# A graph network of four layers on 8 cores: the first eight maxima of the second group found in the first slot loop, and a zero matrix of 128 columns

## The chip, the cores and the metric

The kernel runs on the 8 cores of one Trainium2 chip. Each core works on 8 of 64 graphs, and nothing is exchanged between the cores. The time is the device time of the slowest core, in microseconds (us); the time of a kernel is the median of its runs.

## The reference, cut to what matters

A graph has 256 nodes with 128 features and a sparse, non-negative 256x256 adjacency matrix: about 9 of a row's entries are not zero. Four layers follow each other, each in the form `x = x + layer(relu(layernorm(x)), adj)`. Layer 0 is a graph convolution, layer 1 an attention in hyperbolic space over all pairs of nodes. Layer 3 is four small layers of matrix products with the adjacency normalised by rows and by columns. Layer 2 makes a message for every pair of neighbours:

```python
m_j = einsum('bnd,do->bno', node_features, W1[:D])
m_i = einsum('bnd,do->bno', node_features, W1[D:])
pre = m_j[:, None, :, :] + m_i[:, :, None, :] + b1
msg = gelu(_layernorm(pre, g1, be1), approximate=False)
agg = einsum('bijo,bij->bio', msg, adjacency)
updated = _layernorm(concatenate([node_features, agg], -1) @ W2 + b2, g2, be2)
```

Pairs whose adjacency is zero add nothing, so the kernel makes messages for the non-zero entries only. For this it must find, for each of the rows, the largest entries and their places.

## The kernel before, in words

A core's 8 graphs are two groups of 4 (`GB`). Nodes lie on partitions, so a group is 8 units (`UNITS`) of 128 nodes. `HALF` is 4 units. The program is the same sequence on each of the engines TensorE (PE), VectorE (DVE), ScalarE (ACT), GpSimd (POOL) and SyncE (SP, which issues all DMAs): layer 0 of group 0, `mix(a=0, z_=1)`, `slots(0)`, `mix(a=1, g=0)`, `slots(1)`, `mix(g=1)`. In `mix`, `a` names the group whose layer 1 is made, `z_` the one whose layer 0 is made beside it and `g` the one whose layer 3 is made beside it. The second mix thus makes layer 1 of group 1 beside layer 3 of group 0. Each engine runs its own list of instructions in the order in which it is written; the lists are tied together by semaphores, each a counter that one engine raises and another waits for. So the order of work on an engine is fixed by hand.

**Finding the neighbours.** Eight maxima of each row are found at a time: `maxima` (L1297 to L1301) is one instruction per unit over 128x256 entries, L1300, and a drain. `their_places` (L1303 to L1309) finds their column numbers, one match load and one search per unit (L1306), copies the values (L1307), drains and casts the places (L1309). `cross_out` (L1311 to L1314) overwrites the entries found, so that the next round finds the next eight (L1313). There are three rounds, up to 24 neighbours in a row. `slot_places(a, r)` files a round in `value` and `index`, and behind the last fills the table of the overflow and raises `index_ready` (L1323). In the second mix VectorE does the first round (`maxima`, `slot_places(a, 0)`) between clipping four matrices (L1589) and the multiplications `weights` (L1593), `log_ratio` (L1597) and `coefficients` (L1602), each four instructions over 128x512. The `cross_out` of this round follows them; then come `tangents` (L1604 to L1637), whose eight first products (L1610) read TensorE's support products `support` (L2249), followed by L1614, L1621, L1624 and L1625, and then rounds two and three.

**What TensorE does beside it.** In the second mix it goes through six layer-3 items (L2113 to L2115), the four support products, six more items, then `turn_index` (L2286), which waits for `index_ready`, `gather_overflow` (L2271), the last four items, and the start of the slots. A layer-3 item waits for GpSimd's subtractions (L632) of what ScalarE has copied from PSUM; GpSimd takes the power of layer 1 (L697), which waits for VectorE's `norm2_ready` (L1637), between its items 7 and 8.

**The slot loop.** `slots(g)` makes the messages of one neighbour of every node per step. Steps 0 to 9 (`BASE`) always run, and step 10 follows in either branch of a test on the number of slots needed; with this data all engines take the branch `Else`. In a step VectorE takes two statistics in PSUM (L1362), normalises the step before (L1370, two halves of four), takes the variances (L1366), which release GpSimd's power (L546) whose result the next normalisation needs, and writes two one-hot matrices (`pick`, L1351), for which a row of indices has come by DMA. ScalarE seeds PSUM (L818), squares (L827) and applies GELU (L864); TensorE gathers (L1904), adds a shift (L1947) and sums up (L1927; for step 8, the overflow, L1914 and L1934). Steps with a branch are written as `with dve.If_cmp(reg, BASE, "IS_GT")` ... `with dve.Else()`, which is one test and jump on each engine.

**The start of the second mix on VectorE.** `first_features`, `needed_slots`, a clamp (L1704), then `update_stats` (L1522), which waits for TensorE's update products of group 0.

**The zero matrix.** `zero16` is 128x512 zeros in bf16, reset by GpSimd at the start. Products with it open and close sums in PSUM banks: `zero16[:, 0:P]` as weights, all 512 columns streamed (L1942, L2025, L2321, L2334).

## Time and profile before

| what | us |
|---|---|
| median of 3 runs (lowest, highest) | 507.81 (503.4, 510.4) |
| the profiled execution's own time | 507.55 |
| its span, core 0 | 505.7 |
| spans of the other cores | 498.6 to 503.6 |
| busy on core 0: PE, DVE, ACT, POOL | 369.4, 368.1, 272.0, 225.1 |

The profile is of one execution, on the core that ended last. Times in it count from the first instruction. A timeline row gives start, duration, engine, line, operation, what is written and read with shapes, the number of instructions, and in brackets the idle time before it with who ended it. In the page's chain of waits, PE has 41% of the span and DVE 37%; L1306 stands there with 3%, L1300 and L1313 with 2% each. PE, DVE and the others run through the two mixes at 208 to 352 us and through the slot loops at 154 to 208 and 362 to 421 us.

### The profile page before, as it was taken

What the parts mean: (1) busy time and instruction counts of PE and PEld (TensorE: products, weight loads), DVE (VectorE), ACT (ScalarE), POOL (GpSimd) and SP (SyncE); (2) the same over time, 40 slices, a digit from 0 to 9 for tenths busy, and PEclk for the clock granted to TensorE, in tenths of its full rate; (3) what the DMA queues carried; (4) which work ended last, traced back from release to release, by engine and by line L of the source; (5) the groups of instructions that cost most, each with busy time, mean ns of one, the idle gap of its engine ahead of it and who ended that gap; (6) DMA issues with size and microseconds to landing.
All of it is one profiled execution on the core that took longest, in us unless ns stands there. A gap on an engine that the chain in (4) does not pass through costs nothing.

```text
span 505.7 us, 8623 instructions; the slowest of 8 cores (498.6 to 505.7 us)
## 1 busy us (share of the span) xinstructions
PE 369.4 (73%) x2801; PEld 322.6 (64%) x2819; DVE 368.1 (73%) x1210; ACT 272.0 (54%) x727; POOL 225.1 (45%) x193
## 2 busy tenths in 40 slices
PE   1624574468376998958376498799789987599997
PEld 1424232367355998854165497699669977489996
DVE  1287899998989886778999999972789643962111
ACT  4632685757146856459375733213578536676531
POOL 6004054402444984615658545125179752592210
PEclk9955556779569999977678799959989989589999
DMA  6694000010002110000000000010522000000001
GB/s 136 68 249 115 2 1 0 1 48 1 0 1 86 64 43 7 3 1 1 0 0 1 1 1 3 0 49 19 155 62 65 18 8 2 2 0 1 1 1 43
DMA packets 20878, 15.90 MB, mean 31 GB/s; under 512 B 3984, under 2 KB 17936, under 8 KB 20816
## 3 DMA queue, kind: packets, MB, share of 16 engines
q1 hardware_dynamic: 20816, 15.16, 12.1%
q8 instruction: 28, 0.46, 0.4%
q14 instruction: 34, 0.28, 0.2%
HBM read 13.97 MB, written 1.18 MB: 30 GB/s over the span
## 4 chain that ended last, share of the span: by engine, by line
PE 41%; DVE 37%; DVEq 6%; issue 5%; DMA 3%; SPq 3%; ACT 3%; POOL 2%; ACTq 0%
PE n_bank_d L1927 7%; PE n_bank_b L1904 3%; DVE v_top_at L1306 3%; PE n_bank_c L1904 3%; DMA all_W<-in_L_gnn_W 3%; PE n_bank_d L2114 3%; PE n_bank_d L2113 3%; PE n_bank_d L2115 3%; DVE v_adj L1313 2%; PE n_bank_b L2231 2%; DVE v_top L1300 2%; PE n_bank_a L1947 2%; PE n_bank_c L2113 2%; DVE v_diff L1585 2%; PE n_bank_d L1934 2%
## 5 line engine op out<-in xcount | busy, mean ns | idle before, releaser
L546 POOL TENSOR_TENSOR v_prstd<-v_pvar,all_neg_half 128x8 f32<-128x8 f32 x22 | 38.9, 1769 | 41.5 <-DVE v_pvar L1366 41.5
L632 POOL TENSOR_TENSOR v_sd_low<-v_sd_whole,v_sd 128x512 fp32r<-128x512 f32 x16 | 22.9, 1433 | 47.8 <-ACT v_sd L804 47.8
L2113 PE MATMUL n_bank_c<-all_l_w,v_fT 128*128 128x256 f32 x112 | 40.6, 362 | 3.5 <-POOL v_fT_low L632 3.5
L540 POOL TENSOR_TENSOR v_diag<-v_value,all_ident 128x512 f32<-128x512 f32 x40 | 41.0, 1044 | 0.8 <-PE n_bank_d L1934 0.7
L1762 DVE TENSOR_TENSOR v_sd_low<-v_sd_whole,v_sd 128x512 fp32r<-128x512 f32 x16 | 14.5, 914 | 36.7 <-ACT v_sd L804 36.7
L1927 PE MATMUL n_bank_d<-v_diag,v_msg 128*128 128x128 f32 x320 | 39.8, 278 | 0.0
L803 ACT ACTIVATE v_sd_whole<-n_bank_c 128x512 f32<-128x512 f32 x32 | 19.1, 598 | 36.8 <-PE n_bank_c L2115 36.3
L864 ACT ACTIVATE v_msg<-n_bank_a 128x512 f32<-128x512 f32 x44 | 25.3, 592 | 24.3 <-PE n_bank_a L1947 20.4
L1927 PEld LDWEIGHTS n_bank_d<-v_diag,v_msg 128*128 128x128 f32 x320 | 37.6, 192 | 0.4
L632 POOL TENSOR_TENSOR v_fT_low<-v_fT_whole,v_fT 128x256 fp32r<-128x256 f32 (+1 forms) x26 | 22.5, 865 | 27.7 <-ACT v_fT L812 27.5
L2115 PE MATMUL n_bank_c<-all_l_w,v_fT_low 128*128 128x256 f32 x112 | 33.6, 300 | 0.0
L2114 PE MATMUL n_bank_c<-v_l_w_low,v_fT 128*128 128x256 f32 x112 | 33.5, 299 | 0.0
L1370 DVE SCALAR_TENSOR_TENSOR n_bank_a<-n_bank_b,v_prstd,all_bc_L_gnn_g 128x128 f32<-128x128 f32 x96 | 26.0, 351 | 4.7 <-POOL v_prstd L546 4.7
L2231 PE MATMUL n_bank_b<-v_hT 128*128 128x256 f32 x32 | 17.5, 643 | 13.1 <-DVE v_pair L1577 13.1
L1904 PEld LDWEIGHTS n_bank_b<-v_parts,v_onehot 128*128 128x128 f16 x384 | 23.9, 100 | 3.6 <-ACT n_bank_b L818 1.6
L1904 PE MATMUL n_bank_b<-v_parts,v_onehot 128*128 128x128 f16 x384 | 26.0, 224 | 0.2 <-ACT n_bank_b L818 0.2
L2114 PEld LDWEIGHTS n_bank_c<-v_l_w_low,v_fT 128*128 128x128 f32 x112 | 23.5, 210 | 1.2
L1947 PE MATMUL n_bank_a<-v_be_part,all_ones 128*128 128x512 bf16 x44 | 17.1, 392 | 9.6 <-DVE n_bank_a L1370 9.6
L2113 PEld LDWEIGHTS n_bank_c<-all_l_w,v_fT 128*128 128x128 f32 x112 | 23.7, 211 | 0.1
L1370 DVE SCALAR_TENSOR_TENSOR n_bank_a<-n_bank_c,v_prstd,all_bc_L_gnn_g 128x128 f32<-128x128 f32 x80 | 21.7, 351 | 2.5 <-POOL v_prstd L546 1.6
L2115 PEld LDWEIGHTS n_bank_c<-all_l_w,v_fT_low 128*128 128x128 f32 x112 | 23.3, 208 | 0.0
L811 ACT ACTIVATE v_fT_whole<-n_bank_d,all_l_c 128x256 f32<-128x256 f32 x24 | 11.4, 477 | 21.7 <-PE n_bank_d L2115 21.7
(366 smaller groups left out, 1307.6 us busy)
## 6 DMA issues: line engine op xcount, KB each, us to landing
v_spread<-slot_rows SPq DMA_DIRECT2D x20, 256.0 KB, 3.2
v_adj<-in_adj SPq DMA_DIRECT2D x8, 256.0 KB, 5.5
v_adj_l<-in_adj SPq DMA_DIRECT2D x8, 256.0 KB, 3.6
v_ring<-in_x SPq DMA_DIRECT2D x2, 512.0 KB, 9.7
out_x<-v_xout SPq DMA_DIRECT2D x8, 128.0 KB, 1.9
v_wu<-in_L_gnn_wu SPq DMA_DIRECT2D x4, 192.0 KB, 2.9
v_spread<-over_rows SPq DMA_DIRECT2D x2, 256.0 KB, 3.2
all_W<-in_L_gnn_W SPq DMA_DIRECT2D x2, 128.0 KB, 13.2
```

Source lines behind the costliest of these rows:

```text
L540: nc.gpsimd.tensor_tensor(diag[step % 2][:, some], value[:, some, rank:rank + 1].broadcast_to((P, HALF, D)), ident[:].rearrange("p (a d) - ...
L546: nc.gpsimd.tensor_tensor(prstd[:, step % 2], pvar[:], minus_half, ALU.pow).then_inc(sem["prstd_ready"], 1)
L632: return nc.gpsimd.tensor_tensor(low, whole, high, ALU.subtract)
L864: nc.scalar.activation(msg[par][:, units(half_)], ps_z[:, units(half_)], ACT.Gelu).then_inc(sem["msg_ready"], 1)
L1370: return v.scalar_tensor_tensor(z[:, u], ps_m[par][:, u], prstd[:, par, u:u + 1], bc["L2_gnn_g1"][:], ALU.mult, ALU.mult)
L1904: ins = nc.tensor.matmul(ps_m[par][:, u], onehot[:, par, k, u * P:(u + 1) * P], parts[:, u // NB * NB + k, t], start=False, stop=False, sk ...
L1927: ins = nc.tensor.matmul(ps_agg[:, u // NB, (u % NB) * P:(u % NB + 1) * P], msg[par][:, u], diag[par][:, u], start=False, stop=False, skip ...
L1947: nc.tensor.matmul(ps_z[:, units(half_)], keep["ones16"][:], be1_part[:].rearrange("p (a d) -> p a d", a=1).broadcast_to((P, HALF, D)), st ...
L2113: nc.tensor.matmul(acc, weights[0], moving[0], start=start, stop=False, skip_group_check=True)
L2114: nc.tensor.matmul(acc, weights[0], moving[1], start=False, stop=False, skip_group_check=True)
L2115: return nc.tensor.matmul(acc, weights[1], moving[0], start=False, stop=stop, skip_group_check=True)
L2231: nc.tensor.matmul(acc, hT[:, b, kj * P:(kj + 1) * P], hT[:, b], start=True, stop=False)
```

## The change

VectorE gets two new tiles, `next_top` and `next_top_at`. In `slots(0)` one maximum over a unit of the second group's adjacency (`first_maximum`) stands between the statistics and the normalisation of each of the steps 1 to 8. Behind the ten base steps, ahead of the branch, come a drain and the places of the first four units; the other four stand in the second mix ahead of `update_stats`. Where the second mix had `maxima` and `slot_places(a, 0)`, `keep_first` now copies values and places; `cross_out` there reads `next_top`. The zero matrix has 128 columns, and the products that stream 512 of its columns read the 128 four times by a broadcast view.

```diff
-        zero16 = plan.sb("zero16", [P, 4 * P], BF16)
+        zero16 = plan.sb("zero16", [P, P], BF16)
...
+        next_top = plan.sb("next_top", [P, UNITS, 8])
+        next_top_at = plan.sb("next_top_at", [P, UNITS, 8], U32)
...
+        zeros = zero16[:].rearrange("p (a d) -> p a d", a=1).broadcast_to((P, HALF, D))
...
+            def first_maximum(a, u):
+                v.max(next_top[:, u], adj[a][:, u])
+
+            def first_places(a, some):
+                for u in some:
+                    v.max_index(next_top_at[:, u], next_top[:, u], adj[a][:, u])
+
+            def keep_first(a):
+
+                v.tensor_copy(value[:, :, 0:EIGHT], next_top[:])
+                dve.drain()
+                v.tensor_copy(index[:, :, 0:EIGHT], next_top_at[:])
...
-            def cross_out(a):
+            def cross_out(a, found=top):
                 for u in range(UNITS):
-                    v.match_replace(adj[a][:, u], top[:, u], adj[a][:, u], LOWEST)
+                    v.match_replace(adj[a][:, u], found[:, u], adj[a][:, u], LOWEST)
                 dve.drain()
...
                     message_stats(par, 1).then_inc(sem["stats_done"], 1)
+                    if g + 1 < GROUPS and 1 <= step <= UNITS:
+                        first_maximum(g + 1, step - 1)
                     if step:
                         normalise(step - 1, 0)
...
                 for step in range(BASE):
                     dve_step(step, picks=step + 1 < BASE)
+                if g + 1 < GROUPS:
+                    dve.drain()
+                    first_places(g + 1, range(HALF))
                 def pairs(first):
...
                 if l3 and l1:
+                    first_places(a, range(HALF, UNITS))
                     update_stats((0, 1))
...
                     if l3:
-                        maxima(a)
-                        slot_places(a, 0)
+                        keep_first(a)
                         for b in range(GB):
                             weights(b)
...
                 if l1 and l3:
-                    cross_out(a)
+                    cross_out(a, next_top)
...
-                    nc.tensor.matmul(bank_d[:, b], zero16[:, 0:P], zero16[:], start=True, stop=False, skip_group_check=True)
+                    nc.tensor.matmul(bank_d[:, b].rearrange("p (a d) -> p a d", a=HALF), zero16[:], zeros, start=True, stop=False, skip_group_check=True)
```

The other four products with `zero16` change in the same way.

## Rows read from the trace of the kernel before

**Rows 1.** List of cores: span and mean granted TensorE clock

```profile
core 0: 505.7 us, clock 0.838
...
core 7: 503.6 us, clock 0.831
```

**Rows 2.** Chain that ended last, 268 to 362 us: start us, us, what

```profile
276.05 2.62 DVE v_top L1300 x8
278.75 3.26 DVE v_top_at L1306 x9
```

**Rows 3.** Timeline of TensorE, 312 to 362 us: start, us, engine, line, what

```profile
314.37 0.47 PE L2113 MATMUL n_bank_c<-all_l_w,v_fT 128*128 128x256 f32 x1 [2.44 <-POOL v_fT_low L632]
...
327.16 1.01 PE L2286 MATMUL n_bank_b<-v_ident,v_index 128*32 128x128 bf16 x8 [3.73 <-DVEq L1323]
328.10 7.04 PE L2271 MATMUL n_bank_a<-v_over_tab,v_owner 128*128 128x30 f32 x32
```

**Rows 4.** VectorE's queue, the drains of L1308: ns min/median/max, starts

```profile
L1308 DVEq DRAIN  x6: 2450/2451/2452, 58.0 to 323.9; - x6
```

**Rows 5.** Timeline of VectorE, 282 to 291 us

```profile
282.28 4.09 DVE L1593 TENSOR_TENSOR v_gate<-v_pair,v_gate 128x512 f32<-128x512 f32 x4
286.29 5.21 DVE L1597 TENSOR_TENSOR v_diff<-v_diff,v_pair 128x512 f32<-128x512 f32 x4
```

**Rows 6.** Timeline of TensorE, 292 to 298 us

```profile
292.80 1.13 PE L2249 MATMUL n_bank_b<-v_h,v_pair 128*128 128x129 f32 x8
...
295.61 2.02 PE L2249 MATMUL n_bank_a<-v_h,v_pair 128*128 128x129 f32 x16
```

**Rows 7.** Timelines of VectorE and GpSimd, 301 to 306 us

```profile
301.15 0.22 DVE L1614 SCALAR_TENSOR_TENSOR v_s_alpha<-v_s_dot,n_bank_b 128x2 f32<-128x2 f32 x2
...
305.43 0.70 DVE L1625 TENSOR_TENSOR v_s_hu<-v_s_ka,v_s_p 128x8 f32<-128x8 f32 x1
...
305.37 0.75 POOL L632 TENSOR_TENSOR v_fT_low<-v_fT_whole,v_fT 128x256 fp32r<-128x256 f32 x1
```

**Rows 8.** Timeline of all engines, one step of the first slot loop

```profile
172.68 1.80 POOL L546 TENSOR_TENSOR v_prstd<-v_pvar,all_neg_half 128x8 f32<-128x8 f32 x1 [0.33 <-DVE v_pvar L1366]
...
173.29 0.76 DVE L1362 BATCH_NORM_STATS2 v_pstats<-n_bank_c 128x6 f32<-128x256 f32 x2
...
174.52 2.17 DVE L1370 SCALAR_TENSOR_TENSOR n_bank_a<-n_bank_b,v_prstd,all_bc_L_gnn_g 128x128 f32<-128x128 f32 x8 [0.46 <-POOL v_prstd L546]
```

**Rows 9.** Timeline of VectorE and the chain, step 1 of the first slot loop

```profile
157.91 2.15 DVE L1370 SCALAR_TENSOR_TENSOR n_bank_a<-n_bank_b,v_prstd,all_bc_L_gnn_g 128x128 f32<-128x128 f32 x8
...
157.32 0.67 DVE v_pstats L1362 x2
```

**Rows 10.** Timeline of all engines, the branch behind the first base loop

```profile
196.02 0.16 DVE L1366 TENSOR_SCALAR v_pvar<-v_pstats 128x8 f32<-128x8 f32 x1
...
196.69 0.58 ACT L864 ACTIVATE v_msg<-n_bank_a 128x512 f32<-128x512 f32 x1
...
198.49 0.76 DVE L1362 BATCH_NORM_STATS2 v_pstats<-n_bank_b 128x6 f32<-128x256 f32 x2 [2.30 <-PE n_bank_b L1904]
199.16 0.60 ACT L864 ACTIVATE v_msg<-n_bank_a 128x512 f32<-128x512 f32 x1 [1.90 <-issue]
```

**Rows 11.** Timeline of VectorE, the update's addition in the second mix

```profile
216.53 1.23 DVE L1522 TENSOR_TENSOR v_upd<-n_bank_d,all_bc_L_gnn_b 128x1024 f32<-128x1024 f32 x1 [2.31 <-PE n_bank_d L2177]
```

**Rows 12.** Windows (us, busy by engine, PEclk, DMA, GB/s) and TensorE, first mix

```profile
327.00:335.00 8.00, 7.84 (x40) 7.68 (x42) 7.05 (x28) 2.78 (x6) 1.95 (x2) 0.50 0.27 71
335.00:352.00 17.00, 17.00 (x125) 16.84 (x127) 6.88 (x26) 3.63 (x8) 5.33 (x4) 0.86 0.01 3
...
119.58 3.65 PE L2271 MATMUL n_bank_a<-v_over_tab,v_owner 128*128 128x30 f32 x32
```

**Rows 13.** Timelines of VectorE and GpSimd, second round's maxima, 310 to 314 us

```profile
310.54 2.70 DVE L1300 MAX8 v_top<-v_adj 128x8 f32<-128x256 f32 x8
...
310.71 1.65 POOL L697 TENSOR_TENSOR v_s_norm<-v_s_norm2c,v_half 128x8 f32<-128x8 f32 x1 [4.59 <-DVE v_s_norm2c L1637]
```

More of the change, by code:

```diff
@@ L2024, in slots @@
                 for b in range(2):
-                    ins = nc.tensor.matmul(bank_d[:, b], zero16[:, 0:P], zero16[:], start=False, stop=True, skip_group_check=True)
+                    ins = nc.tensor.matmul(bank_d[:, b].rearrange("p (a d) -> p a d", a=HALF), zero16[:], zeros, start=False, stop=True, skip_group_check=True)
                 ins.then_inc(sem["agg_done"], 1)
@@ L2319, in start_slots @@
                         for c in range(2):
-                            ins = nc.tensor.matmul(ps_m[par][:, c * HALF:(c + 1) * HALF], zero16[:, 0:P], zero16[:],
+                            ins = nc.tensor.matmul(ps_m[par][:, c * HALF:(c + 1) * HALF], zero16[:], zeros,
                                                    start=True, stop=False, skip_group_check=True)
@@ L2332, in start_slots @@
                     for c in range(2):
-                        nc.tensor.matmul(ps_z[:, units(c)], zero16[:, 0:P], zero16[:], start=True, stop=False, skip_group_check=True)
+                        nc.tensor.matmul(ps_z[:, units(c)], zero16[:], zeros, start=True, stop=False, skip_group_check=True)
                 if l3:
```

## The prediction

> **What bounds the kernel now.** I read the list of cores first. Core 0 ends last with a span of 505.7 us; the execution took 507.55 us, so 1.85 us lie around the span. The median of the three runs is 507.81 us, 0.26 us above that, and I sum against 507.55. Core 7 is next with 503.6 us, 2.1 us behind [rows 1]; this will matter for the clock.
>
> Then the chain of waits over the second mix stage, where the change takes work out. The chain runs through VectorE, and two of its pieces are the eight maxima of the second group's first round, 276.05 to 278.67 us, and their eight places, 278.75 to 282.01 us [rows 2]. So the removed work lies on the path that sets the end. Where does it hand over? The timeline of TensorE shows it: TensorE sits idle for 3.73 us until VectorE's last drain of the third round (L1323), turns the indices at 327.16 us, and then gathers the overflow [rows 3]. After that TensorE works nearly without a gap up to the second slot loop. Whatever VectorE gains at 327 us, up to 3.73 us plus what TensorE itself gains, passes on.
>
> **What is removed.** Eight maxima take 2.62 us on the chain (2.70 from the first start to the last end) and eight places with their match loads 3.26 us [rows 2, 13]. The stage goes from the first maximum near 276.0 to the two small copies that stay; the multiplications of the weights follow at 282.28 us [rows 2, 5]. The copies (about 0.36 us, from 281.92) stay, so 5.9 us leave VectorE here.
>
> How much of 5.9 us arrives? The weights now start near 276.4. Three sets of four products over 512 elements follow: weights (4.09 us), log ratios (5.21 us) and coefficients [rows 5]. Even with all three at 5.21 us the last coefficient is there at 276.4 + 15.6 = 292.0 us. That is before TensorE is ready: it works on layer-3 items until about 292.6 and began the support products at 292.80 [rows 6]. So here TensorE takes over as the bound. Its 32 products then run back to back. The last 16 took 2.02 us [rows 6]; all 32 take about 3.9, from 292.6 to 296.5, instead of ending at 297.6. VectorE's eight dot products have been done for three images by then; the last two take 0.5 us, and the step behind them (L1614), at 301.15 us now [rows 7], comes at 297.0. That is 4.1 us, not 5.9: 1.8 us are lost to TensorE's order of work.
>
> Behind it VectorE is dense up to 327 us. Between 301.4 and 306.1 it is slowed by GpSimd: a 128x8 product (L1625) takes 0.70 us beside a GpSimd subtraction that begins at 305.37 and lasts 0.75, and both end within 0.01 us of each other [rows 7]. With VectorE 4.1 us early and GpSimd (fed by TensorE through ScalarE) only 1.2 us early, the overlaps shift. At least nothing vanishes, at most what GpSimd worked there, some 1.5 us (two such subtractions). A new overlap is likely beside a lost one, so I take 0.6 us. The index is ready 4.7 us earlier (4.1 to 5.6).
>
> What is late next at 327? TensorE, but not by much: its layer-3 items end at about 323.4 (327.16 less 3.73). They start 1.2 us earlier behind the support products, and the 2.44 us wait at 314.37 for GpSimd [rows 3] goes, because GpSimd stood there behind a power (L697) that waits for VectorE at 310.5, now at about 306. That gives 323.4 - 1.2 - 2.4 = 319.8 us against an index at 322.4. VectorE still sets the hand-over, with some 2.6 us of TensorE idle ahead of it instead of 3.73. The whole 4.7 us passes.
>
> **What is added in the slot loop.** One maximum in each of steps 1 to 8. In a regular step VectorE's variance releases GpSimd's power of 1.80 us (172.68), VectorE does the one-hots and two statistics, sits idle 0.46 us and normalises at 174.52 [rows 8]. This ring of VectorE and GpSimd sets the step of 4.15 us. A maximum behind the statistics occupies VectorE for some 0.34 us (2.70/8 [rows 13]), from about 174.0 to 174.4, inside the 0.46: cost 0 in steps 2 to 7, with 0.1 us to spare; without this cover it is 0.34 each. In step 8 both engines wait for TensorE's extra products, 0. Step 1 is different: the statistics are followed at once by the normalisation at 157.91, with no idle time between them, since the one-hots had waited for the first DMA, and its statistics are on the chain [rows 9]: +0.33 us. Bounds of the eight: 0.33 to 2.7 us.
>
> Then a drain and four places at the end of the base loop, before the branch. VectorE is idle 2.30 us there, put down to TensorE, and four places need 1.6 us, so they look free. But TensorE's first half of that gather was done near 197.3, and the statistics began at 198.49. They come 2.47 us after the START of the variance at 196.02; ScalarE, with another kind of work, goes on at 199.16, 2.47 us after the start of its last GELU at 196.69, and the profile names no releaser ("issue") [rows 10]. I read this as the price of the branch, the same on both engines, counted from the last instruction issued. What stands ahead of the branch is then not hidden by it, unless the sequencer runs ahead. It does: the drain behind the places and their copy lasts 2.45 us [rows 4] of the 3.4 us that 17 instructions take, so those were issued in about 0.9 us, 0.055 us each. The drain (0.15) and eight instructions (0.45) delay the branch by 0.6 us; the places then run during the branch. I take +0.6; bounds 0 (the wait is TensorE's) and 1.8 (no running ahead). Who waits: the normalisation of step 9, then TensorE, which is idle there.
>
> A rule on each side. The Trainium skill, Advanced Engine Details and Errata, Control Flow Timing, gives a compare and branch as about 108 ns; by that page the 2.3 us are a wait for work and the places cost nothing, so the sum would be 0.6 us lower. The Trainium skill, Runtime: NRT & Kernel Launch, Instruction fetch mechanics, says a taken branch out of the fetched pages waits for a transfer of its target. The two equal delays above side with the second.
>
> The other four places (1.6 us) stand before the update's statistics, where VectorE is idle 2.31 us for TensorE [rows 11]: cost 0, with 0.7 to spare; 1.6 if the cover is gone.
>
> **What only moves or shrinks.** The keep of value and index costs the same two copies. The zero matrix: the products still stream 512 columns, one 128-column block repeated; GpSimd's reset of it gets shorter at the start, where nobody waits for it. Cost 0; no row shows both forms in use here, so I keep 0 to 0.5 us for the 20 products together. No queue of DMAs is touched; no wait is added.
>
> **Sum.** -4.7 + 0.33 + 0.6 = -3.8 us: 507.55 - 3.8 = 503.8 us.
>
> **Rivals.**
> B, the clock stays up. After the 3.73 us of idle TensorE ran at a granted clock of 0.50 (1.2 GHz) [rows 12], and gathered the overflow in 7.04 us; in the first mix, at 2.4 GHz, the same 32 products took 3.65 us [rows 3, 12]. The mean of 0.86 over 335 to 352 us [rows 12] is 4.8 us at half speed, so the low stretch goes from 327.2 to about 339.8, and would be 6.3 us shorter at full speed. For it: the idle shrinks. Against it: 2.6 us remain, close to what precedes the fall now. If core 0 alone is spared, core 7 ends last: 503.6 + 1.85 - 3.8 = 501.6; both spared, 497.5.
> C, slower: the maxima hold GpSimd's power as well as VectorE, so each costs twice, 0.34 on either engine of the ring: 8 x 0.68 = 5.4 us more, 507.55 - 4.7 + 5.4 + 0.6 = 508.9. It decides from 0.5 us per maximum on. Against it: in round two eight maxima run from 310.54 beside GpSimd's power at 310.71, which takes 1.65 us, no more than alone [rows 13].
> D, the branch waits for the places to be done: +1.8 in place of 0.6: 505.0.
> E, the saved time is absorbed: a GpSimd overlap or a late TensorE item holds the index where it is. All cost, no gain: 508.5. Against it: 3.73 us of idle.
>
> **How the numbers follow.** Forecast 0.55, B 0.15 (0.10 at 501.6, 0.05 at 497.5), C 0.05, D 0.15, E 0.10. The three runs of before spread over 7 us, so every case carries a us or two of its own. Range 499.0 to 507.8: it holds the forecast and D with all bounds and the larger part of B, and leaves out C, E and both cores spared. A measurement of this kernel can tell about 2% (10 us) from no change: faster needs under 497.7, slower over 518. Faster 0.08, same 0.90, slower 0.02.
>
> **What would show it.** Right: steps 2 to 7 still 4.15 us; the statistics after the branch about 3.07 us behind the variance's start; the weights directly behind the owners and clips; the support products back to back; the wait of 2.44 us gone; the index about 4.7 us earlier against the clips; a TensorE idle of 2 to 3 us before it. Wrong: a step of 4.5 us or a power over 1.9 us (C); a gap of 4.2 us at the branch (D); TensorE waiting for no VectorE at the index (E); 32 overflow products in 3.7 us (B).

## The result and the profile after

The changed kernel takes 504.81 us (median), the kernel before, timed beside it, 506.74 us. Some executions of either kernel fall into a slower state at a lower clock; without them the ratio is 0.9952, 95% interval 0.993 to 0.9973: 2.4 us faster, between 1.4 and 3.5. Its profiled execution took 504.43 us; the slowest core is now core 3.

The list of cores (span and mean granted clock of TensorE):

```profile
core 0: 497.7 us, clock 0.832
...
core 3: 502.6 us, clock 0.830
```

All rows of the changed kernel below are of core 3. First the timeline of VectorE in step 1 of the first slot loop and at the branch behind it (start us, us, engine, line, operation, idle time before it and its releaser):

```profile
154.93 0.76 DVE L1378 BATCH_NORM_STATS2 v_pstats<-n_bank_c 128x6 f32<-128x256 f32 x2
155.61 0.41 DVE L1307 MAX8 v_next_top<-v_adj 128x8 f32<-128x256 f32 x1
155.93 2.15 DVE L1386 SCALAR_TENSOR_TENSOR n_bank_a<-n_bank_b,v_prstd,all_bc_L_gnn_g 128x128 f32<-128x128 f32 x8
...
194.71 0.16 DVE L1382 TENSOR_SCALAR v_pvar<-v_pstats 128x8 f32<-128x8 f32 x1
194.96 0.09 DVE L1311 MATCH_VALUE_LOAD v_next_top_at<-v_next_top,v_adj 128x8 f32 x1
...
196.22 0.42 DVE L1311 FIND_INDEX8 v_next_top_at<-v_next_top,v_adj 128x8 uint32<-128x256 f32 x1
198.06 0.76 DVE L1378 BATCH_NORM_STATS2 v_pstats<-n_bank_b 128x6 f32<-128x256 f32 x2 [1.42 <-PE n_bank_b L1925]
```

The maximum stands between statistics and normalisation with no idle time beside it. At the branch, statistics come 3.35 us behind the variance's start on this core and 3.47 on the mean of eight; before it was 2.47 [rows 10]. The four places are over at 196.64 us, so work alone does not fill the gap.

The second mix on VectorE:

```profile
256.63 0.69 DVE L1592 TENSOR_TENSOR v_rowT_low<-v_adjT,v_rowT_high 128x512 fp32r<-128x512 f32 x1 [0.44 <-issue]
257.24 5.76 DVE L1606 TENSOR_TENSOR v_diff<-v_pair 128x512 f32<-128x512 f32 x4
...
268.63 3.21 DVE L1266 TENSOR_SCALAR v_owner<-n_bank_b,v_node_of 128x256 f32<-128x256 f32 x8
271.77 1.42 DVE L1610 TENSOR_SCALAR v_diff<-v_diff 128x512 f32<-128x512 f32 x4
273.11 1.31 DVE L1315 COPY v_value<-v_next_top 128x64 f32<-128x64 f32 x1
274.49 1.17 DVE L1317 CAST v_index<-v_next_top_at 128x64 bf16<-128x64 uint32 x1
...
294.99 0.29 DVE L1631 SCALAR_TENSOR_TENSOR v_hn<-n_bank_b,v_h 128x128 f32<-128x128 f32 x1 [7.81 <-PE n_bank_b L2270]
...
298.25 0.22 DVE L1635 SCALAR_TENSOR_TENSOR v_s_alpha<-v_s_dot,n_bank_b 128x2 f32<-128x2 f32 x2
```

The maxima and places are gone between the clips (L1610) and the products. VectorE is through so early that it waits 7.81 us for TensorE at the dot products. L1635 (which was L1614 [rows 7]) comes 29.6 us behind the owners (L1266), where it was 32.8. The first row holds a stall of 0.44 us that was not there before; more of it below.

TensorE in the same stretch and at the hand-over of the index, and windows over both (us, busy by engine, PEclk, DMA share, GB/s):

```profile
285.89 0.61 PE L2156 MATMUL n_bank_c<-all_l_bias,all_ones 128*128 128x512 bf16 x1 [6.67 <-POOL v_fT_low L635]
...
293.89 1.95 PE L2270 MATMUL n_bank_b<-v_h,v_pair 128*128 128x129 f32 x16
295.68 1.95 PE L2270 MATMUL n_bank_a<-v_h,v_pair 128*128 128x129 f32 x16
...
324.20 0.61 PE L2307 MATMUL n_bank_b<-v_ident,v_index 128*32 128x128 bf16 x8 [3.31 <-DVEq L1339]
324.74 6.11 PE L2292 MATMUL n_bank_a<-v_over_tab,v_owner 128*128 128x30 f32 x32
```

```profile
286.00:294.00 8.00, 8.00 (x45) 7.73 (x45) 1.18 (x5) 3.01 (x6) 4.27 (x5) 0.65 0.00 0
294.00:300.00 6.00, 6.00 (x54) 5.96 (x53) 3.64 (x29) 1.54 (x4) 1.50 (x2) 1.00 0.01 3
...
324.50:331.00 6.50, 6.50 (x40) 6.38 (x37) 5.73 (x22) 2.63 (x6) 1.95 (x2) 0.60 0.15 48
...
324.20:358.60 34.40, 32.59 (x233) 30.20 (x234) 22.04 (x74) 13.96 (x33) 9.05 (x6) 0.85 0.23 71
```

The same stretch of the kernel before, core 0, from the index to the second slot loop:

```profile
327.16:362.69 35.53, 33.57 (x231) 31.25 (x234) 20.94 (x73) 13.95 (x33) 9.08 (x6) 0.82 0.23 69
```

The support products run back to back. TensorE's layer-3 items ahead of them begin only when GpSimd's subtraction (L635) is done, and run at a granted clock of 0.65. On this core the overflow gather takes 6.11 us instead of 7.04 [rows 3], as the clock falls to half partway through it. On cores 2 and 5 it takes 7.04 us as before, and yet they reach the second loop as soon behind the index as the others (34.2 to 34.5 us on all eight). What is shorter is the whole time at the lower clock up to the second loop, twice one less the granted clock, times the length: 10.2 us on all eight cores here, 10.2 to 13.5 before (11.9 on the mean).

Where did 2.4 us come from? The table gives the means over the eight cores of each profiled execution, each the difference of two starts in VectorE's or TensorE's timeline: from the first loop's first statistics (L1378) to the update's addition (L1542), to the owners (L1266), to L1635, to the second loop's zero product (L1963), and the sum of the four. "Gap" is the time from variance to statistics at the branch. Each row is one execution: the changed kernel taken twice differs by up to 0.5 us in a column, and the seven kernels with nothing ahead of the branch have gaps of 2.47 to 2.63 us.

```
                              loop 1 +   update to  owners    L1635 to
                       gap    update     owners     to L1635  loop 2    sum
before                 2.47   61.71      52.61      32.80     61.12    208.23
changed                3.47   63.31      53.35      29.23     60.29    206.17
changed, second time   3.45   63.00      53.82      28.92     60.35    206.09
zero matrix alone      2.63   61.71      52.51      32.79     61.10    208.10
added work alone       3.38   62.79      53.84      31.40     60.29    208.32
removed work alone     2.51   61.89      52.29      29.05     60.52    203.75
all moved              2.53   61.82      51.89      28.99     60.33    203.04
places in step 8       2.50   62.59      52.01      28.91     60.37    203.88
eight places           4.21   64.68      52.95      29.33     60.37    207.32
drain only             3.15   64.71      53.27      29.00     60.31    207.28
two maxima             3.40   63.52      52.07      29.10     60.52    205.21
round two early        3.46   63.94      53.57      29.45     52.74    199.70
both moves             2.53   61.89      52.23      28.93     54.57    197.61
before, rd. two early  2.55   61.87      52.30      39.55     54.09    207.81
```

Of the changed kernel: +1.6 in the first loop, +0.7 up to the owners, -3.6 in the stretch that lost the work, -0.8 behind it: -2.1 us.

### The profile page after: what moved, and what is told of

Same layout as the page of the kernel before. It is cut to its first block, busy times and chain, and to the rows that moved or that the text cites. A ratio compares the mean times of both kernels' runs of the same rounds, so it can differ in the third digit from the quotient of the medians.

```text
span 502.6 us, 8641 instructions; the slowest of 8 cores (495.2 to 502.6 us)
## 1 busy us (share of the span) xinstructions
PE 373.6 (74%) x2819; PEld 325.7 (65%) x2819; DVE 363.6 (72%) x1210; ACT 272.2 (54%) x727; POOL 223.2 (44%) x193
## 4 chain that ended last, share of the span: by engine, by line
PE 45%; DVE 31%; issue 6%; ACT 5%; DVEq 4%; DMA 4%; POOL 3%; SPq 2%; ACTq 0%
PE n_bank_d L1948 6%; PE n_bank_b L1925 4%; PE n_bank_d L2134 3%; PE n_bank_d L2135 3%; PE n_bank_d L2136 3%; PE n_bank_c L1925 3%; DMA all_W<-in_L_gnn_W 3%; DVE v_top_at L1322 3%; PE n_bank_b L2252 2%; DVE v_adj L1329 2%; PE n_bank_a L1968 2%; PE n_bank_d L1955 2%; PE n_bank_c L2134 2%; PE n_bank_c L2136 2%; PE n_bank_c L2135 2%
## 5 line engine op out<-in xcount | busy, mean ns | idle before, releaser
L635 POOL TENSOR_TENSOR v_sd_low<-v_sd_whole,v_sd 128x512 fp32r<-128x512 f32 x16 | 21.6, 1348 | 48.0 <-ACT v_sd L807 48.0
L867 ACT ACTIVATE v_msg<-n_bank_a 128x512 f32<-128x512 f32 x44 | 25.7, 593 | 25.4 <-PE n_bank_a L1968 21.1
L635 POOL TENSOR_TENSOR v_fT_low<-v_fT_whole,v_fT 128x256 fp32r<-128x256 f32 (+1 forms) x26 | 20.8, 802 | 29.3 <-ACT v_fT L815 29.3
L1925 PE MATMUL n_bank_b<-v_parts,v_onehot 128*128 128x128 f16 x384 | 27.1, 229 | 0.2 <-ACT n_bank_b L821 0.2
L1925 PEld LDWEIGHTS n_bank_b<-v_parts,v_onehot 128*128 128x128 f16 x384 | 24.9, 103 | 3.6 <-ACT n_bank_b L821 1.2
L2134 PEld LDWEIGHTS n_bank_c<-all_l_w,v_fT 128*128 128x128 f32 x112 | 23.8, 212 | 0.1
```

What stands on the lines that cost most here:

```text
L635: return nc.gpsimd.tensor_tensor(low, whole, high, ALU.subtract)
L867: nc.scalar.activation(msg[par][:, units(half_)], ps_z[:, units(half_)], ACT.Gelu).then_inc(sem["msg_ready"], 1)
L1925: ins = nc.tensor.matmul(ps_m[par][:, u], onehot[:, par, k, u * P:(u + 1) * P], parts[:, u // NB * NB + k, t], start=False, stop=False, sk ...
L2134: nc.tensor.matmul(acc, weights[0], moving[0], start=start, stop=False, skip_group_check=True)
```

## The experiments

Kernels were timed in three sets, each against its own runs of the kernel before: the first four below; then the places in step 8, the eight places, the second round early and both moves; then the drain only, the two maxima, the changed kernel again and the kernel before with the second round early. Where an expectation counts the runs, the fourth is "all of the added loop work moved" and the seventh "the second round early".

**The added work alone.** The changed kernel, with the old first round kept in the mix:

```diff
                     if l3:
-                        keep_first(a)
+                        maxima(a)
+                        slot_places(a, 0)
...
-                    cross_out(a, next_top)
+                    cross_out(a)
```

> The changed kernel, but the old first round (eight maxima, eight places) is back in the second mix stage and its results are the ones used; the early ones are computed and thrown away. So this is the kernel before plus all that the change adds. My account from the two traces: 0.33 us in step 1, 0 in steps 2 to 8, 0.9 to 1.2 us at the branch: 1.3 to 1.5 us over the kernel before, first statistics of the first loop to the start of the second mix 57.1 us against 55.7. My prediction's sum for this side: +0.93. Rival D (the branch waits for the places): +2.1, statistics 4.3 us behind the variance's start. Rival (the cost is zero and the gain was simply smaller than thought): 0 +- 0.5.

Measured: 505.21 us, ratio 0.9957 (0.9926 to 0.9988), so not slower than before. The branch is where I put it (gap 3.38 us, 61.71 to 62.79), and up to the owners 1.2 us are lost too. But the stretch to L1635, with the same work as before, is 1.4 us shorter. No theory had this. Two engines trade places there. VectorE and GpSimd of this kernel:

```profile
271.90 1.42 DVE L1610 TENSOR_SCALAR v_diff<-v_diff 128x512 f32<-128x512 f32 x4
273.24 2.70 DVE L1303 MAX8 v_top<-v_adj 128x8 f32<-128x256 f32 x8
279.55 2.49 DVE L1614 TENSOR_TENSOR v_gate<-v_pair,v_gate 128x512 f32<-128x512 f32 x4
...
281.95 2.49 DVE L1618 TENSOR_TENSOR v_diff<-v_diff,v_pair 128x512 f32<-128x512 f32 x4
284.36 2.49 DVE L1623 SCALAR_TENSOR_TENSOR v_pair<-v_diff,v_gate 128x512 f32<-128x512 f32 x4
...
271.86 2.60 POOL L635 TENSOR_TENSOR v_colA_low<-v_adj_l,v_colA_high 128x512 fp32r<-128x512 f32 x1
...
283.49 4.48 POOL L635 TENSOR_TENSOR v_sd_low<-v_sd_whole,v_sd 128x512 fp32r<-128x512 f32 x1 [7.09 <-ACT v_sd L807]
```

And VectorE and GpSimd of the kernel before at the same operations:

```profile
271.47 4.58 DVE L1589 TENSOR_SCALAR v_diff<-v_diff 128x512 f32<-128x512 f32 x4
...
272.87 1.47 POOL L632 TENSOR_TENSOR v_colA_low<-v_adj_l,v_colA_high 128x512 fp32r<-128x512 f32 x1
```

Four clips take 1.42 us or 4.58, and GpSimd's subtraction beside them is long where they are short (2.60 against 1.47 us). Of the three sets of four products behind them the first (L1614) runs here with no GpSimd work beside it, in 2.49 us; before it overlapped with a subtraction and took 4.09 [rows 5]. The second and the third also take 2.49 us here (the second took 5.21 [rows 5]), and the subtraction that begins at 283.49, beside them, takes 4.48 us where the one in its place takes 1.8 in the changed kernel. It ends 1.1 us behind the last of them, about what one takes alone (1.26). One engine works and the other stands. The long subtraction has its price: TensorE's support products begin 27.0 us behind the owners on the mean of the cores, 24.6 before. The Trainium skill, GPSIMD Engine Reference, Specifications, says that GpSimd shares its SBUF interfaces with VectorE, and that instructions with two SBUF inputs or in a two-port mode contend; these rows agree. So the kernel before paid for the first round together with slow clips and products, and which engine is slow is settled by who comes first.

**The removed work alone.** The changed kernel without the loop's maxima and without places; VectorE's start fills two tables once:

```diff
-                    if g + 1 < GROUPS and 1 <= step <= UNITS:
-                        first_maximum(g + 1, step - 1)
...
-                if g + 1 < GROUPS:
-                    dve.drain()
-                    first_places(g + 1, range(HALF))
...
-                    first_places(a, range(HALF, UNITS))
...
+            v.memset(next_top[:], 1.0)
+            v.memset(next_top_at[:], 0)
```

> The changed kernel without the eight maxima and eight places of the second group's first round: two tables filled once with constants (1.0 and 0) stand in their place, so the second group's first eight slots name node 0 with weight 1 and its first round is left out altogether. This is the kernel before less all that the change takes out. My account: the gain of the second mix is about 3.6 us at the step behind the dot products (L1635, 29.6 us after the owners on most cores against 32.8), 0 between it and the index, and 0.5 to 0.8 at the index's hand-over, so 4.0 +- 0.7 us under the kernel before. My prediction's sum for this side: -4.7. Rival E (the time is absorbed at the index): 0 to -1.5. If the pieces add up, this and the run with the cost alone differ from the kernel before by amounts whose sum is what the changed kernel differs by (-2.4). All gathers of the first eight slots of group 2 read one row; if that changes their loop, its steps (4.15 us) show it and the time is compared up to the second loop only.

Measured: 499.86 us, ratio 0.9854 (0.9821 to 0.9887), that is -7.4 us (-5.7 to -9.1). Up to the second loop it is -4.5 us, within the account, with -3.8 of it in the stretch to L1635 and -0.6 behind it. The rest of the total is in the second loop (57.2 us against 57.9) and behind it, where the constants make other data; it is no pure measure. The pieces do not add: the two halves make +0.1 and -4.5 us up to the second loop, and the changed kernel, which is both, -2.1, so that it gains 2.3 us less than they do. The table says where. From the owners to L1635 the halves gain 1.4 and 3.75 us, the changed kernel 3.6: in all three VectorE is early and waits for TensorE at the dot products (6.4 to 7.9 us), so the second gain has nothing left to shorten (1.6 us). Behind L1635 the halves gain 0.8 and 0.6 us, and the changed kernel 0.8, not 1.4 (0.6 us). The rest is 0.3 us more in the first loop and 0.2 less up to the owners.

**The zero matrix alone.** The kernel before with this edit of the change only, and the broadcast view in the products that read it:

```diff
-        zero16 = plan.sb("zero16", [P, 4 * P], BF16)
+        zero16 = plan.sb("zero16", [P, P], BF16)
...
```

> The kernel before with the zero matrix of 128 columns alone. 0 +- 0.5 us against the kernel before, the zero products as long as before. If the repeated 128-column block were slower to stream than a plain 512-column row, up to +0.5.

Measured: 506.57 us, ratio 0.9998 (0.9971 to 1.0026). A pair of zero products takes 0.59 to 0.61 us in either form. It costs nothing.

**All of the added loop work moved.** No maximum in step 1 and nothing between the last variance and the branch:

```diff
+                    if g + 1 < GROUPS and step == UNITS:
+                        first_maximum(g + 1, UNITS - 2)
+                        first_maximum(g + 1, UNITS - 1)
+                        first_places(g + 1, range(2))
                     dve.wait_ge(sem["gathered"], (gathers + step) * 2 + 1)
...
-                    if g + 1 < GROUPS and 1 <= step <= UNITS:
-                        first_maximum(g + 1, step - 1)
+                    if g + 1 < GROUPS and 2 <= step < UNITS:
+                        first_maximum(g + 1, step - 2)
...
+                    if g + 1 < GROUPS and step == UNITS:
+                        first_places(g + 1, range(2, HALF))
                     variances(step)
...
-                if g + 1 < GROUPS:
-                    dve.drain()
-                    first_places(g + 1, range(HALF))
```

> The changed kernel with its added work moved: no maximum in step 1, six maxima in steps 2 to 7, the last two and two places ahead of step 8's first wait, two places behind its normalisations, and nothing between the last variance and the branch (no drain, no places). Account from the traces: step 1 gives back 0.33, the branch 0.9 to 1.2 (statistics again 2.47 us behind the variance's start), step 8 takes it if its 2.4 us of waiting hide it: 1.2 us under the changed kernel, 3.6 under the kernel before. Rival (the 1.4 us longer first loop came from something else, such as code that lies elsewhere or a step that is late anyway): no difference from the changed kernel, and still 3.4 us behind the variance's start. Rival (step 8 has no room): step 8 longer than 6.6 us by up to 1.3.

Measured: 502.7 us, ratio 0.9876 (0.9826 to 0.9925): -6.3 us, against -3.6 expected. The gap is 2.53 us, step 8 takes 6.61 us as before, and the first part of the table is back at 61.82. But the stretch to the owners is 1.5 us shorter than in the changed kernel too, with the same code there. The added work alone has this loss as well (53.84 us), and the removed work alone has not (52.29), so it comes with the added work and is no part of the 2.3 us above.

**The places in step 8.** Only the drain and the four places leave the branch:

```diff
+                    if g + 1 < GROUPS and step == UNITS:
+                        first_places(g + 1, range(HALF))
                     dve.wait_ge(sem["gathered"], (gathers + step) * 2 + 1)
...
-                if g + 1 < GROUPS:
-                    dve.drain()
-                    first_places(g + 1, range(HALF))
```

> The changed kernel with the drain and the four places taken away from the branch and put ahead of step 8's first wait, where VectorE waits 1.2 to 1.6 us for a gather; the maxima stay in steps 1 to 8. Theory 'the branch costs': 0.9 us come back at the branch (statistics 2.45 us behind the variance's start, as in the run with all of it moved, not 3.35), and the stage up to the second mix is 56.2 to 56.4 us, 0.33 above the kernel before. Because TensorE then idles 0.9 us less there, its low stretches fall as in the kernel before: the update-to-owners stretch is 52.0 to 52.6 us instead of 53.35. Expected: 504.5 less 1 to 3, close to the run with all of it moved, 0.3 us above it. Rival 'step 1 costs': the whole difference between the changed kernel and the one with all of it moved comes from step 1; then this run stays within 0.5 us of the changed kernel.

Measured: 503.53 us, ratio 0.9889 (0.9828 to 0.995). The gap is 2.50 us and the stretch to the owners 52.01 us, as expected, but not for the reason that I gave. The first part of the table is still 0.9 us longer than before (62.59), all of it in steps 1 to 3 (4.64, 4.35 and 4.32 us on the mean, 4.07, 4.16 and 4.16 before). The expectation put this down to TensorE's idle time at the branch. VectorE of this kernel, core 3, at the place of the stall:

```profile
255.36 0.42 DVE L1589 CAST v_colA_high<-v_adj_l 128x512 fp32r<-128x512 f32 x1
255.85 0.69 DVE L1591 TENSOR_TENSOR v_rowT_low<-v_adjT,v_rowT_high 128x512 fp32r<-128x512 f32 x1
256.46 4.68 DVE L1605 TENSOR_TENSOR v_diff<-v_pair 128x512 f32<-128x512 f32 x4
```

GpSimd of this kernel, and then GpSimd of the changed kernel:

```profile
257.32 1.57 POOL L635 TENSOR_TENSOR v_sd_low<-v_sd_whole,v_sd 128x512 fp32r<-128x512 f32 x1 [10.86 <-ACT v_sd L807]
```

```profile
257.74 1.33 POOL L635 TENSOR_TENSOR v_sd_low<-v_sd_whole,v_sd 128x512 fp32r<-128x512 f32 x1 [10.86 <-ACT v_sd L807]
```

Without the stall of 0.44 us (the ordinary step between the two rows is 0.07), VectorE has 0.86 us before GpSimd starts, and its four differences take 4.68 us; with it 0.50 us, and they take 5.76. It is so on every core of every kernel: 5.76 to 5.78 us on the cores with the stall, 4.67 to 4.69 on those without. The stall and the 1.1 us that it sets off make 1.5 us up to the owners. The stall has no releaser in the profile. It is on all 8 cores of one kernel or on none, always at this one line (L1592, L1591 in one kernel), and goes by kernel like this:

```
stall at v_rowT_low, update to owners 52.95 to 53.84 us: changed (both times),
  added work alone, eight places, drain only, round two early
none there, 51.89 to 52.61 us: before, zero matrix alone, removed work alone,
  all moved, places in step 8, two maxima, both moves, before with round two early
```

What the first list shares is the number of VectorE's instructions ahead of the line: 25 more than in the kernel before (8 maxima, the drain, 8 places as two instructions each). The two moved kernels and "both moves" have 24 more, "two maxima" 31, the others none or nearly none. One drain less, and the stall is not there. Counted in VectorE's records, drains and other instructions of the sequencer included, the row with the stall has exactly 945 others ahead of it in all five kernels of the first list.

The kernel before has such a stall too (0.45 us at another line, L1245), and a third place tests the count. Behind the second loop the changed kernel has executed as many VectorE instructions as the kernel before, 25 more and 25 fewer, and both have a stall of 0.45 us there at the same row (L1156, now L1159). The kernel before on core 0, and then "all moved" on core 3:

```profile
431.07 0.76 DVE L1156 BATCH_NORM_STATS2 v_mv<-v_ring 128x6 f32<-128x256 f32 x2 [0.45 <-issue]
```

```profile
419.42 0.76 DVE L1159 BATCH_NORM_STATS2 v_mv<-v_ring 128x6 f32<-128x256 f32 x2
```

The row has 1451 records ahead of it in every kernel with this stall, 1450 in the two moved kernels and "both moves", and 1428, 1476 and 1457 in "removed work alone", "added work alone" and "two maxima"; none of these six has the stall. So the place goes with the count of instructions. That the sequencer waits for its instructions there is my reading; the traces show the places and the counts, not the cause.

**Eight places ahead of the branch.**

```diff
-                    first_places(g + 1, range(HALF))
+                    first_places(g + 1, range(UNITS))
...
-                    first_places(a, range(HALF, UNITS))
```

> The changed kernel with all eight places ahead of the branch and none before the update's statistics. The places take 3.26 us in all, 1.6 more than now. Theory 'the branch is counted from when its sequencer gets there, and it runs ahead of the work': the eight further instructions cost 8 x 0.055 = 0.45 us, but VectorE's own work (0.16 variance + 3.3 places) then ends after the branch is taken, so the statistics come at about 3.6 to 3.8 us behind the variance's start. Theory D 'the branch waits for the work': 3.35 + 1.65 = 5.0 us. Update side: unchanged or 0.5 less where its idle time was short. If TensorE's longer idle time at the branch also brings a low stretch of its clock forward, the whole is 1 to 2 us above the changed kernel, else 0.3.

Measured: 505.64 us, ratio 0.9975 (0.9942 to 1.0008). The gap is 4.21 us: above the first theory's 3.6 to 3.8, below D's 5.0. VectorE of core 1:

```profile
194.02 0.16 DVE L1382 TENSOR_SCALAR v_pvar<-v_pstats 128x8 f32<-128x8 f32 x1
...
197.11 0.42 DVE L1311 FIND_INDEX8 v_next_top_at<-v_next_top,v_adj 128x8 uint32<-128x256 f32 x1
198.06 0.76 DVE L1378 BATCH_NORM_STATS2 v_pstats<-n_bank_b 128x6 f32<-128x256 f32 x2 [0.52 <-issue]
```

The last place ends at 197.53 and the statistics follow 0.53 us later. If the branch began only when the places were done, some 2.3 us would lie between [rows 10]. D is wrong; the branch runs beside the places, at least in part. But the gap is not a plain count of issues either: from four to eight places it grows by 0.74 us, 0.09 for each instruction, and VectorE still idles ahead of the statistics. The update side did not get shorter: the update's addition comes 6.51 us behind L1500, a small step early in the second mix (5.94 in the changed kernel), with a second stall of 0.40 us at L1228 on all cores.

**The drain only.** The drain stays ahead of the branch, all eight places stand before the update's statistics:

```diff
                 if g + 1 < GROUPS:
                     dve.drain()
-                    first_places(g + 1, range(HALF))
...
-                    first_places(a, range(HALF, UNITS))
+                    first_places(a, range(UNITS))
```

> The changed kernel with the drain kept ahead of the branch and no places there; all eight places stand before the update's statistics. Line through the two runs that have places there (four: 3.47 us from the variance's start to the statistics, eight: 4.21; 0.74 for eight instructions, 0.09 each): a drain alone gives 3.47 - 0.74 = 2.73 us, 0.26 over the kernel before. If the branch counted from the end of the work instead (0.16 variance, drain), it would be 2.5. If the drain itself is what holds the branch (it lets the sequencer on only when VectorE is empty), 3.3 or more. At the update the four further places take 1.6 us; on the cores with 1.9 us of idle time left they cost nothing, on those with 0.3 us 1.3. Whole: 0 to 1.5 us under the changed kernel.

Measured: 506.83 us, ratio 0.9954 (0.9917 to 0.999). The gap is 3.15 us on the mean of the cores. VectorE of core 3:

```profile
191.40 0.16 DVE L1382 TENSOR_SCALAR v_pvar<-v_pstats 128x8 f32<-128x8 f32 x1
194.48 0.76 DVE L1378 BATCH_NORM_STATS2 v_pstats<-n_bank_b 128x6 f32<-128x256 f32 x2 [2.92 <-PE n_bank_b L1924]
```

My line gave 2.73 and missed. So the drain alone costs 0.68 us (3.15 - 2.47; 0.5 to 0.7 against the kernels with nothing there) and the eight instructions of four places 0.32 (3.47 - 3.15), 0.04 each. The eight behind them cost 0.74, more than twice as much; why stays open, as no run here shows how far the sequencer can run ahead. The four further places cost 0.6 us at the update (6.52 us behind L1500, 5.94 in the changed kernel). The rest of the longer first part, some 1.1 us, lies in the first steps of the loop, which differ from core to core (4.3 to 5.1 us for step 1 by the medians), so that this run settles the gap and not the total.

**Two maxima in a step.**

```diff
                         first_maximum(g + 1, step - 1)
+                        if 2 <= step <= 7:
+                            v.max(top[:, step - 1], adj[g + 1][:, step - 1])
```

> The changed kernel with a second maximum (of a unit whose result is thrown away) in each of steps 2 to 7. My prediction's slack: 0.46 us of idle time in a step, of which one maximum takes 0.34 and leaves 0.12; two take 0.68, so each of the six steps is 0.2 us longer (4.37 instead of 4.15) and the stage 1.3. Rival C (a maximum also holds GpSimd's power): a step of 4.15 + 0.2 + 0.34 or more. Rival (the ring of the two engines has more room than the 0.46 shows): 4.15 us still.

Measured: 502.01 us, ratio 0.9896 (0.9861 to 0.9931). A step takes 4.25 us (4.15 with one maximum or none), so the room of a step is 0.57 us and not 0.46, and C is out: GpSimd's power beside two maxima (170.59 and 170.92 us on core 3) is as long as ever:

```profile
169.29 1.80 POOL L549 TENSOR_TENSOR v_prstd<-v_pvar,all_neg_half 128x8 f32<-128x8 f32 x1 [0.43 <-DVE v_pvar L1382]
...
170.59 0.40 DVE L1307 MAX8 v_next_top<-v_adj 128x8 f32<-128x256 f32 x1
170.92 0.40 DVE L1415 MAX8 v_top<-v_adj 128x8 f32<-128x256 f32 x1
```

The kernel with more work is 2.4 us faster than the changed one (0.9896 against 0.9944 in the same set, the intervals overlapping a little): 1.3 to 1.8 us up to the owners, where its stall has moved away, and 1.7 to 1.9 in the second loop (56.91 us against 58.85 and 58.60), whose code is the same. The maxima were not added to move the stall; that it is gone with six more instructions agrees with the count above. The rest of the difference, in the second loop, is not explained.

**The changed kernel a second time.**

> The changed kernel as it is, beside the other runs of this call, so that they are compared on one chip. 504.5 +- 1.5 us, 2.4 under the kernel before, the mean span of the eight cores 1.9 under.

Measured: 504.68 us, ratio 0.9944 (0.9915 to 0.9972). The stall, the gap and the sum of the table are the same again.

**The second round early.** VectorE's 7.81 us of idle time ahead of the dot products are filled:

```diff
                 if l1 and l3:
                     cross_out(a, next_top)
+                    maxima(a)
+                    slot_places(a, 1)
...
-                    for r in range(1, RANKED // EIGHT):
-                        if r > 1:
-                            cross_out(a)
-                        maxima(a)
-                        slot_places(a, r)
+                    cross_out(a)
+                    maxima(a)
+                    slot_places(a, 2)
```

> The changed kernel with the second round's maxima and places (6.4 us with the copies) moved from behind the tangents to directly behind the first crossing-out, where VectorE idles 6.6 to 7.8 us for TensorE's support products. If that idle time covers them, the step behind the dot products stays (29.6 us after the owners) and the index comes 6.4 us earlier; TensorE idles 3.2 us ahead of the index now, so 3.2 us of it pass on and TensorE's layer-3 items set the hand-over: 3 to 3.5 us under the changed kernel. Rival (port): VectorE's work beside GpSimd's subtractions holds these up, as they feed TensorE (one took 4.48 us instead of 1.78 in the run with the cost alone), and the support products start up to 2.7 us later: 0.5 to 1 us under the changed kernel or none.

Measured: 499.15 us, ratio 0.9846 (0.9792 to 0.99): 5.4 us under the changed kernel, more than expected. VectorE and then TensorE of core 0:

```profile
289.87 2.71 DVE L1303 MAX8 v_top<-v_adj 128x8 f32<-128x256 f32 x8
...
297.60 0.29 DVE L1631 SCALAR_TENSOR_TENSOR v_hn<-n_bank_b,v_h 128x128 f32<-128x128 f32 x1 [1.32 <-PE n_bank_b L2270]
```

```profile
323.40:331.00 7.60, 7.60 (x70) 7.44 (x70) 7.15 (x25) 2.61 (x5) 1.19 (x2) 1.00 0.24 78
331.00:342.00 11.00, 11.00 (x95) 10.93 (x94) 6.12 (x21) 2.71 (x6) 4.92 (x4) 1.00 0.01 2
```

The dot products still wait 1.32 us for TensorE, so 6.4 us of work were free. TensorE has no idle time ahead of the index any more, and its clock stays at 1.00 through the gather, which takes 3.76 us (4.29 on core 5, the only one where it falls within the gather). The index is 3.4 us earlier on the mean of the cores; behind it another 4.2 us come with the higher clock. That is rival B, reached in another way.

**The same move on the kernel before.** The edit of the last run, with `cross_out(a)` in place of the first line.

> The kernel before with the second round alone moved ahead of the dot products, as in the seventh run. There VectorE has no idle time ahead of the dot products (they follow the crossing-out at once), so 6.4 us of work in front of them make the step behind them 6.4 us later and the index no earlier: 0 +- 1 us against the kernel before at the index, and the layer-3 items of TensorE that wait for this group's update later too, +0.5 to +1. If it gains 3 us or more, the seventh run's gain has nothing to do with the idle time that the change opened.

Measured: 505.74 us, ratio 0.9972 (0.9944 to 1.0). L1614 comes 6.8 us later and what follows takes 7.0 us less: -0.4 us at the second loop. The expected 0 +- 1 us at the index missed: the index comes 2.7 us later behind the owners. But TensorE has no idle time ahead of it here either, and 3.0 us come back behind it with the higher clock. So the part of the gain that lies ahead of the index (3.4 us earlier there, 2.7 later here) needed the idle time that the change had made; the part behind it goes with TensorE's idle time ahead of the index.

**Both moves.** The edits of "all of the added loop work moved" and "the second round early" together.

> The added work moved into steps 2 to 8 (as in the fourth run) and the second round moved ahead of the dot products (as in the seventh). If the two are independent: the fourth run's 502.7 less 3 to 3.5, that is 499.3 us, faster than both the kernel before and the changed one. If the second move only brings VectorE to TensorE's layer-3 items, it shows as TensorE without idle time ahead of the index.

Measured: 495.71 us, ratio 0.9784 (0.9737 to 0.983), 11 us under the kernel before, the lowest median of all (its interval overlaps with that of the second round early). TensorE again has no idle time ahead of the index.

## Why the prediction was right or wrong

The forecast was -3.8 us (503.8) and the measured change -2.4 (1.4 to 3.5). The median of 504.81 lies in the range, and "within 2%" came true. The direction and most of the mechanism held; the sizes of three terms did not, and one effect was not in the sum.

- **The gain at the support products**, forecast 4.1 us: 3.6 on the mean of eight cores, 4.6 on two of them. TensorE did take over as the bound, with its products back to back. What I took to be its own order of work is GpSimd's: the layer-3 items wait for its subtraction (6.67 us) and on six cores ran longer at the lower clock. There the support products begin 24.9 to 25.4 us behind the owners, on the other two 23.8; before it was 24.4 to 24.7, and I had put them 0.2 us earlier.
- **0.6 us for fewer overlaps with GpSimd**: nothing. From L1635 to TensorE's turning of the index it takes 25.94 us, 25.92 before. This term is wrong.
- **The whole gain passes the index**: yes. TensorE still idles 3.31 us there (forecast 2 to 3). Behind the index TensorE spends 10.2 us at the lower clock instead of 11.9, which at half speed is the 0.8 us that the table shows there; I had left the clock to B.
- **The slot loop**: right. Step 1 costs 0.30 us (medians of the cores, variance to variance, 4.01 and 4.31; forecast 0.33), steps 2 to 7 stay at 4.16, step 8 at 6.61. The slack was a little larger than 0.46.
- **The branch**, forecast +0.6: +1.0. The sequencer does run ahead of the work, so D fell; that the branch is counted from issue alone fits up to four places and not eight. The drain was mis-sized: 0.68 us instead of 0.15. The places cost 0.32 instead of 0.45. The Trainium skill's figure of some 108 ns (Advanced Engine Details and Errata, Control Flow Timing) fits no gap of this list; ScalarE, which had no work added, takes 2.31 us at the same branch in the run with eight places.
- **"The other four places: cost 0"**: right. The update's addition follows on L1500 in 5.94 us on the mean, 5.98 before (L1479).
- **What the sum lacked**: 25 more instructions on VectorE. They put a stall of 0.44 us ahead of the differences, and VectorE and GpSimd then met the other way round. 1.3 to 1.5 us up to the owners are lost by it. Without the stall and the gap, in the run with the places in step 8, the table's sum is -4.35 us against before. My terms without the branch make -4.4; part of this agreement is luck, as the 0.6 and the 0.8 above change places. For the changed kernel itself the terms go from my sum to the table's: -3.8, +0.5 at the support products, +0.6 for the overlaps, -0.8 for the clock, +0.4 at the branch, +0.7 up to the owners, +0.3 elsewhere in the first loop, that is -2.1.
- **The zero matrix**: 0, as taken. **C** and **E**: not seen. **B**: not here, but where the second round is early.

What stays open: why the second loop, with the same code, takes 56.9 to 58.9 us in these executions. Its slow cores have more time at the lower clock (up to some 10 us, by the sum used above), and I have no experiment that moves it on purpose.

## What to carry to other kernels

Work put into waits of another engine's ring is free only up to that ring's slack, and what stands between the last piece of work and a branch is not in a wait at all. Above all keep a drain away from there. Removing work pays up to the engine that is next, and what is left as idle time must be filled again before it turns into time: the same move of the second round gave nothing before the change and more than twice the change's own gain after it. When two kernels differ by a few tenths of a per cent, look for stalls without a releaser in code that neither touched, and repeat the comparison with one instruction more or less ahead of them. And two halves of a change add up only as long as both shorten the same engine's path: here the second to arrive found TensorE in front.

## What the hardware showed that was not expected

- Four clips of 128x512 took 1.42 or 4.58 us, and a GpSimd subtraction of the same size 1.3 to 4.48, depending on who met whom. 0.44 us of delay turned four differences from 4.68 into 5.76 us.
- The stall without releaser, 0.44 us, at one line on all 8 cores, came and went with one instruction in 25: it stands behind exactly 945 records of VectorE, another behind 1451.
- A drain ahead of a branch delayed what followed by 0.68 us; eight instructions behind it by 0.32, and eight more by 0.74.
- A kernel with six more maxima (2.4 us of VectorE's work) was 2.4 us faster by the medians than the one without.
